# An eight-core transformer block: rope tables loaded earlier, one more norm part on VectorE, a later wait in the down products, no filler products before the FFN, and a new order list

### What is the reference?

```python
x = L0_attn_x                                   # (2, 1024, 512) f32
x = x + attention(layernorm(x))                 # 16 query heads, 4 key heads of 32, rope, causal, wo
x = x + ffn(layernorm(x))
# rope:  q * cos + rotate_half(q) * sin, the same for k
# ffn:   Wg, Wu (4096x512), Wd (512x4096): 4-bit codes through a table of 16 values,
#        times one scale for each block of 32
#        gate, up = xt @ Wg.T, xt @ Wu.T
#        gelu = tanh(0.798 * (gate + 0.0447 * gate**3)) * gate * 0.5 + gate * 0.5
#        out = (gelu * up) @ Wd.T
```

### Which lines change?

Five things change together. The transfer of the rope tables is issued ahead of that of w_q. VectorE norms parts 1 and 2 of the second norm (the two halves of tile 1), ScalarE only part 0 (tile 0), so GpSimd no longer computes the shift of tile 1. A set of down products runs its two high passes of both halves first, and only the low pass waits for the low part of the activations. The filler products go from 13 at the start, (12, 4, 0) behind the first three tiles and 6, 4, 1 between wo and the FFN to 18, (7, 0, 2) and 0, 0, 0. And `AT` has other slots for all kinds of work, with 83 slots in place of 71; `AFTER_A`, the slot from which two more PSUM banks join the ring, goes from 26 to 36.

```diff
-AFTER_A = 26
+AFTER_A = 36
 AT = {
...
-    "rope": (5, 7, 8, 14, 14, 19, 21, 27, 30, 33),
+    "rope": (17, 18, 20, 23, 24, 29, 32, 36, 49, 52),
...
-    "clip": (42, 44, 44, 48, 52, 52, 53, 55, 56, 58, 58, 58, 61, 61, 61, 63, 63, 65, 66, 66, 66, 67, 67, 67),
+    "clip": (51, 53, 55, 55, 57, 57, 57, 57, 58, 60, 60, 60, 62, 63, 63, 64, 64, 64, 71, 71, 71, 71, 71, 71),
...
-    "c_at_hi": (55, 57, 58, 59),
-    "c_at_lo": (68, 70, 70, 70),
+    "c_at_hi": (72, 75, 76, 76),
+    "c_at_lo": (75, 76, 77, 77),
...
-    "c_deviation": (69, 69),
+    "c_deviation": (75, 76),
...
-    "w_full": (31, 55, 66, 67, 68),
-    "w_high": (39, 47, 57, 57, 62),
-    "w_low": (60, 65, 67, 67, 69),
+    "w_full": (65, 71, 72, 74, 76),
+    "w_high": (60, 70, 74, 75, 76),
+    "w_low": (70, 72, 72, 72, 77),
 }
...
-        NORM_BY_VECTOR, NORM_BY_SCALAR = (1,), (0, 2)
+        NORM_BY_VECTOR, NORM_BY_SCALAR = (1, 2), (0,)
...
-        WARM_START, WARM_TILES, WARM_NORM, WARM_FIRST, WARM_SPLIT = 13, (12, 4, 0), 6, 4, 1
+        WARM_START, WARM_TILES, WARM_NORM, WARM_FIRST, WARM_SPLIT = 18, (7, 0, 2), 0, 0, 0
...
+            sp.dma_start(rope[:], rope_in).then_inc(rope_dma, 16)
             sp.dma_start(w_piece(w_raw, True), wq_in).then_inc(w_dma[True], 16)
-            sp.dma_start(rope[:], rope_in).then_inc(rope_dma, 16)
...
                 for t in at("c_deviation", s):
-                    inverse_deviation(t, c_veps, c_rstd, c_shift)
+                    inverse_deviation(t, c_veps, c_rstd)
+                    if t in [C_NORM[n][0] for n in NORM_BY_SCALAR]:
+                        mean_shift(t, c_rstd, c_shift)
...
             def down(i):
                 pe.wait_ge(w_lo_part, weight_order(i, 2) + 1)
-                pe.wait_ge(d_y_lo, i + 1)
+                pe.wait_ge(d_y_hi, i + 1)
                 for t in range(OWN_TILES):
-                    for e in range(2):
-                        for k, (a, b) in enumerate(((0, 0), (0, 1), (1, 0))):
-                            mm = pe.matmul(
-                                bank(6 + t), (act_hi, act_lo)[a][i % 2][:, e * OWN + t * P:e * OWN + (t + 1) * P],
-                                (dn_hi, dn_lo)[b][i % 2][:, e * D:(e + 1) * D],
-                                start=i == 0 and e == 0 and k == 0, stop=i == GROUPS - 1 and e == 1 and k == 2)
+                    passes = [(e, 0, b) for e in range(2) for b in range(2)] + [(e, 1, 0) for e in range(2)]
+                    for k, (e, a, b) in enumerate(passes):
+                        if t == 0 and k == 4:
+                            pe.wait_ge(d_y_lo, i + 1)
+                        mm = pe.matmul(
+                            bank(6 + t), (act_hi, act_lo)[a][i % 2][:, e * OWN + t * P:e * OWN + (t + 1) * P],
+                            (dn_hi, dn_lo)[b][i % 2][:, e * D:(e + 1) * D],
+                            start=i == 0 and k == 0, stop=i == GROUPS - 1 and k == len(passes) - 1)
```

More of the change, by code:

```diff
@@ L58 @@
 EARLY_ITEMS = 2
-AFTER_A = 26
+AFTER_A = 36
 EARLY = ((0, 0), (0, 1), (1, 0), (1, 1), (0, 2))
 AT = {
[L62 to L70, removed]
-    "rope": (5, 7, 8, 14, 14, 19, 21, 27, 30, 33),
[L72 to L100, removed]
-    "clip": (42, 44, 44, 48, 52, 52, 53, 55, 56, 58, 58, 58, 61, 61, 61, 63, 63, 65, 66, 66, 66, 67, 67, 67),
-    "pv": (18, 21, 21, 30, 30, 30, 35, 35, 35, 39, 42, 42, 45, 45, 47, 47, 51, 51, 51, 51, 53, 53, 57, 57, 57,
-        59, 59, 62, 62, 62, 62, 63, 63, 64, 64, 65, 67, 67, 67, 67),
-    "c_at": (61, 67, 70, 70),
-    "c_at_hi": (55, 57, 58, 59),
-    "c_at_lo": (68, 70, 70, 70),
-    "c_proj": (69, 70, 70, 70),
-    "c_x": (70, 70),
-    "c_deviation": (69, 69),
[L110 to L118, removed]
-    "w_full": (31, 55, 66, 67, 68),
-    "w_high": (39, 47, 57, 57, 62),
-    "w_low": (60, 65, 67, 67, 69),
@@ new lines @@
+    "stats": (1, 2, 2, 2, 19, 21, 21, 27),
+    "deviation": (0, 0, 0, 0, 2, 6, 10, 19),
+    "xn": (1, 3, 3, 4, 10, 15, 18, 21),
+    "xt": (0, 0, 1, 1, 5, 9, 11, 13),
+    "xt_hi": (3, 4, 5, 5, 15, 17, 20, 23),
+    "xt_lo": (2, 7, 11, 11, 24, 28, 30, 35),
+    "early": (0, 2),
+    "projection": (2, 2, 2, 2, 3, 10, 12, 14, 17, 21),
+    "v": (7, 7, 8, 8, 20, 22, 26, 29),
+    "rope": (17, 18, 20, 23, 24, 29, 32, 36, 49, 52),
+    "rotated": (1, 1, 3, 17, 18, 31, 32, 36, 42, 50),
+    "k_hi": (10, 13, 16, 19, 26, 31, 34, 37),
@@ new lines @@
+    "k_lo": (3, 7, 10, 22, 33, 34, 41, 52),
+    "k_transposed": (9, 9, 12, 13, 19, 25, 27, 32),
+    "k_stacked": (17, 20, 22, 22, 36, 37, 40, 44),
+    "q_hi": (20, 22, 38, 39),
+    "q_lo": (23, 31, 52, 52),
+    "q_transposed": (13, 15, 30, 36),
+    "q_stacked_even": (24, 27, 42, 43),
+    "q_stacked_odd": (34, 46, 57, 58),
+    "w_kv_hi": (0, 0, 0, 2),
+    "w_q_hi": (5, 5, 5, 5),
+    "w_kv_lo": (3, 7, 8, 8),
+    "w_q_lo": (15, 15, 16, 16),
+    "piece": (14, 15, 17, 20, 24, 25, 26, 27, 28, 29, 34, 35, 36, 37, 37, 38, 39, 39, 39, 42, 42, 42, 45, 45, 45,
+        45, 48, 48, 51, 55, 55, 55, 55, 56, 57, 57, 60, 61, 61, 61),
@@ new lines @@
+    "row_max": (46, 48, 50, 50, 53, 53, 53, 53, 56, 56, 57, 57, 58, 58, 58, 58, 58, 58, 58, 59, 60, 60, 60, 60,
+        62, 62, 63, 63, 64, 65, 65, 65, 65, 65, 66, 67, 67, 69, 69, 69),
+    "max_parts": (35, 50, 56, 56, 57, 61, 63, 70),
+    "max_transposed": (23, 27, 37, 38, 43, 52, 58, 66),
+    "max_stacked": (36, 39, 46, 47, 49, 51, 58, 64),
+    "out_sb": (46, 47, 49, 50, 61, 62, 74, 74),
+    "out_ps": (39, 48, 61, 64, 64, 76, 80, 81),
+    "scaled": (59, 64, 71, 72, 72, 75, 76, 76),
+    "neg_max": (58, 62, 65, 69),
@@ new lines @@
+    "key": (26, 26, 27, 30, 36, 37, 39, 39, 42, 42, 43, 45, 47, 47, 48, 48, 52, 52, 54, 54, 56, 56, 57, 57, 60,
+        61, 61, 62, 62, 64, 65, 67, 71, 71, 72, 72, 73, 73, 76, 76),
+    "exp": (37, 37, 42, 42, 45, 46, 47, 47, 47, 48, 48, 50, 50, 50, 50, 50, 51, 51, 51, 52, 54, 56, 57, 57, 57,
+        61, 61, 62, 62, 62, 64, 65, 65, 70, 70, 70, 71, 71, 72, 72),
+    "clip": (51, 53, 55, 55, 57, 57, 57, 57, 58, 60, 60, 60, 62, 63, 63, 64, 64, 64, 71, 71, 71, 71, 71, 71),
+    "pv": (27, 37, 37, 41, 41, 41, 43, 43, 43, 47, 47, 47, 53, 53, 53, 53, 56, 56, 56, 56, 56, 60, 60, 60, 62,
+        62, 67, 67, 70, 70, 71, 71, 72, 72, 72, 75, 77, 77, 79, 79),
@@ new lines @@
+    "c_at": (74, 80, 82, 82),
+    "c_at_hi": (72, 75, 76, 76),
+    "c_at_lo": (75, 76, 77, 77),
+    "c_proj": (81, 82, 82, 82),
+    "c_x": (77, 77),
+    "c_deviation": (75, 76),
+    "c_xn_act": (77,),
+    "c_xt": (82, 82, 82),
+    "c_xt_hi": (78, 80, 80),
+    "c_xt_lo": (77, 77, 79),
+    "c_xn": (77, 77),
+    "wo_hi": (25, 41, 48, 57),
+    "wo_lo": (32, 55, 62, 69),
+    "pack": (31, 33, 52, 75),
+    "unpack": (50, 51, 53, 64, 64, 64, 65, 68, 69, 70, 70, 72),
+    "w_full": (65, 71, 72, 74, 76),
@@ L554, in _, with inverse_deviation @@
             pool.tensor_copy(ident_r[:], ident[:]).then_inc(pool_consts, 1)
-            def inverse_deviation(n, veps_sem, rstd_sem, shift_sem):
+            def inverse_deviation(n, veps_sem, rstd_sem):
                 pool.wait_ge(veps_sem, n + 1)
@@ L559, in inverse_deviation, with mean_shift @@
                                    ALU.pow).then_inc(rstd_sem, 1)
+            def mean_shift(n, rstd_sem, shift_sem):
                 pool.wait_ge(rstd_sem, n + 1)
@@ L569, in phase_a @@
                                        ALU.add).then_inc(a_veps, 1)
-                    inverse_deviation(n, a_veps, a_rstd, a_shift)
+                    inverse_deviation(n, a_veps, a_rstd)
+                    mean_shift(n, a_rstd, a_shift)
                 for n in at("k_lo", j):
```

### What does the profiler show before the change?

How to read it: one execution, slowest core, us unless ns; L and a number is a source line. 1 busy time by engine, 2 the same in 40 slices (tenths; PEclk the granted TensorE clock), 3 DMA queues, 4 the chain that set the end, 5 groups by cost and what they waited for, 6 DMA issues and landing times.

```text
span 236.5 us, 4576 instructions; the slowest of 8 cores (235.2 to 236.5 us)
## 1 busy us (share of the span) xinstructions
PE 226.4 (96%) x1592; PEld 193.0 (82%) x1592; DVE 188.2 (80%) x352; ACT 165.2 (70%) x253; POOL 181.6 (77%) x195
## 2 busy tenths in 40 slices
PE   7798899999999999899999999999999999999994
PEld 2387789797766657699999999998999999999983
DVE  1479988888888966799999999999999999773332
ACT  2594979888658668589778877887798686663230
POOL 6418963773924737749999999999999999999830
PEclk9999999999999999999999999999999999999999
DMA  5994990000005022043145225513440410000002
GB/s 131 313 270 168 294 326 5 0 0 3 0 3 177 1 63 118 0 175 130 54 179 177 88 92 180 180 45 133 180 171 20 166 44 0 4 0 0 3 0 89
DMA packets 7350, 23.56 MB, mean 100 GB/s; under 512 B 800, under 2 KB 1184, under 8 KB 7072
## 3 DMA queue, kind: packets, MB, share of 16 engines
q1 hardware_dynamic: 7328, 23.27, 29.2%
HBM read 22.74 MB, written 0.52 MB: 98 GB/s over the span
## 4 chain that ended last, share of the span: by engine, by line
POOL 33%; issue 27%; PE 26%; DMA 5%; ACT 3%; DVE 2%; SPq 1%; POOLq 1%; DVEq 0%; ACTq 0%
POOL gu_lo L601 16%; POOL act_lo L661 7%; PE psum L1173 7%; POOL dn_lo L601 6%; DMA x_keys<-in_x_keys 5%; PE psum L1147 4%; PE psum L1129 4%; PE psum L1056 3%; PE psum L1118 1%; PE psum L1269 1%; PE psum L1066 1%; POOL k_nat L589 1%; PE psum L1200 1%; POOL probs L612 1%; PE psum L1191 1%
## 5 line engine op out<-in xcount | busy, mean ns | idle before, releaser
L601 POOL TENSOR_TENSOR gu_lo<-w,gu_hi 128x1024 fp32r<-128x1024 f32 x32 | 77.1, 2446 | 6.6 <-ACT gu_hi L734 6.6
L1056 PE MATMUL psum<-q_stacks,gu_hi 128*128 128x256 f32 x512 | 69.9, 278 | 0.0
L1056 PEld LDWEIGHTS psum<-q_stacks,gu_hi 128*128 128x128 f32 x512 | 64.7, 188 | 1.3
L734 ACT ACTIVATE gu_hi<-w 128x1024 fp32r<-128x1024 f32 x32 | 33.7, 1056 | 12.1 <-DVE w L941 11.4
L1056 PE MATMUL psum<-q_stacks,gu_lo 128*128 128x256 f32 x256 | 40.2, 277 | 0.0
L601 POOL TENSOR_TENSOR dn_lo<-w,dn_hi 128x1024 fp32r<-128x1024 f32 x16 | 39.1, 2444 | 0.8 <-ACT dn_hi L734 0.8
L941 DVE TENSOR_TENSOR w<-values,psum 128x1024 f32<-128x1024 fp8e5 x28 | 34.0, 1214 | 2.2 <-POOL gu_lo L601 1.1
L1056 PEld LDWEIGHTS psum<-q_stacks,gu_lo 128*128 128x128 f32 x256 | 34.2, 188 | 0.0
L749 ACT ACTIVATE probs<-psum 128x512 f32<-128x512 f32 (+1 forms) x40 | 20.7, 549 | 10.1 <-PE psum L1147 7.1
L1269 PE MATMUL psum<-dn_hi,act_hi 128*128 128x512 f32 x64 | 26.3, 411 | 0.2 <-POOL act_lo L661 0.2
L1269 PE MATMUL psum<-dn_hi,act_lo 128*128 128x512 f32 x64 | 25.3, 395 | 0.0
(11 more groups left out here) (124 smaller groups left out, 445.3 us busy)
## 6 DMA issues: line engine op xcount, KB each, us to landing
codes<-in_codes SPq DMA_DIRECT2D x16, 768.0 KB, 5.4
gu_s<-in_gu_scales SPq DMA_DIRECT2D x16, 256.0 KB, 3.7
x_keys<-in_x_keys SPq DMA_DIRECT2D x8, 256.0 KB, 9.5
w_raw<-in_wq SPq DMA_DIRECT2D x1, 1024.0 KB, 9.9
wo_raw<-in_wo SPq DMA_DIRECT2D x1, 1024.0 KB, 6.8
w_raw<-in_wkv SPq DMA_DIRECT2D x1, 512.0 KB, 6.0
x_own<-in_x_own SPq DMA_DIRECT2D x1, 512.0 KB, 11.5
rope<-in_rope SPq DMA_DIRECT2D x1, 320.5 KB, 10.8
```

The source lines that it names most:

```text
L601: pool.tensor_tensor(low_part_of(q, m), weight_slot(q, m)[:], f32(high_part(q, m)), ALU.subtract).then_inc(w_lo_part, 1)
L734: act.activation(high_part(q, m), weight_slot(q, m)[:], ACT.Copy).then_inc(w_hi_part, 1)
L1056: mm = pe.matmul(dst, lhs(a, c), rhs(b, c), start=k == 0 and c == 0, stop=k == len(passes) - 1 and c == DC - 1)
```

### What were the times without the change?

| | before |
|---|---|
| time, median of 3 (lowest to highest) | 238.10 us (238.07 to 238.48) |
| the profiled execution: time, span of its slowest core | 238.29 us, 236.5 us |
| spans of the eight cores | 235.2 to 236.5 us |
| granted TensorE clock | 1.000 on every core |
| busy: TensorE / VectorE / ScalarE / GpSimd | 226.4 / 188.2 / 165.2 / 181.6 us |
| HBM read | 22.74 MB, 98 GB/s over the span |

### Did it help?

The edit cost 0.65% of the run time.

| | before | after |
|---|---|---|
| time, median of 4 runs each (lowest to highest) | 238.15 us (238.07 to 238.48) | 239.81 us (239.68 to 240.03) |
| ratio after / before, 95% interval | | 1.0065 (1.005 to 1.008) |
| span of the slowest core in the profiled execution | 236.5 us (core 5) | 238.2 us (core 1) |
| mean granted TensorE clock of a core | 1.000 | 0.983 to 0.986 |
| last product of wo starts | 94.30 us | 92.93 us |

The kernel is 1.7 us slower. Attention ends 1.4 us earlier, but the first gate product comes 1.1 us later, and the first set of gate products is done 3.0 us later. From there on 1.3 us are given back. (The last four rows are of core 5 before and core 1 after.)

What follows compares the result with a forecast made beforehand. The prediction took TensorE to set the time in the FFN, with GpSimd also busy throughout. It summed 238.1 - 0.3 (tail) - 0.25 (norm) - 0.1 (fillers) - 0.3 (start and list) to about 237.1 us, range 234.6 to 240.0.

Steps and rivals of the forecast that it cites:

- VectorE norms both halves of tile 1: Second norm, before the FFN: VectorE ends its second part at 98.05 us, against ScalarE's 98.41; -0.35, counted as -0.25 us.
- No fillers: Between wo and the FFN: fillers stand mostly in TensorE's idle time, so dropping them was counted as -0.1 us.
- the rival: FFN start without fillers: clock falls to 1.2 GHz, costing 2.8 us, about 240 us; slower by over 0.2% given 0.30.
- Down products: FFN's sets of down products: -0.3 us at the last set, nothing won in the other sets.
- the tail: Last set of down products: four high products cover the wait for the low part, start 229.99 not 230.33 us; -0.3 us.
- In the other sets the low part is ready in time: Down products before the last set: no wait for the low part of the activations, so nothing is won.
- TensorE sets the time: FFN: TensorE, busy for all 40 us of the stretch shown and almost without a gap, bounds the time.
- Start and list: Kernel start and attention: rope tables earlier, w_q later, new list reorders attention; -0.3 us, uncertain by 1.5 us either way.

### Why was the prediction wrong?

I forecast 237.1 us, faster; the kernel took 239.81 us against 238.15 us before, slower. The main cause is two costs between wo's product and the FFN, a stall of VectorE's norm (1.7 us) and a fall of TensorE's clock (1.95 us), that together outweigh what the rest of the change gives. Both were isolated, by the time from the start of wo's last product to ScalarE's reading of the first gate products, a stretch in which the granted clock was otherwise 1.00 (medians of eight cores): 8.03 us before, 12.01 us after; 10.06 us with the fillers put back into the changed kernel; 8.39 us with the fillers and a GpSimd wait that keeps the norm clear; 9.70 us with that wait and no fillers. With both costs gone the kernel took 252.2 us, 1.3 us less than the kernel before beside it (253.6 us, both with a lower clock in the FFN).

**VectorE norms both halves of tile 1: forecast -0.25 us, the step that failed.** I took the 0.41 us that VectorE's part had before and put a second of the same length behind it: the cost of the first part was the term that failed. It took 2.42 us. With the shift of tile 1 gone, GpSimd goes from the reciprocal deviation straight to its 2.34 us subtraction for the down weights, which started at 96.25 us, 0.06 us ahead of VectorE's part, and VectorE's part ended 0.14 us behind it. That GpSimd holds it is shown by the wait: with GpSimd's subtraction put behind the norm parts, both parts took 0.74 us together, not 2.75. And this part of the change alone, made in the old kernel with its fillers kept, gave the same 2.42 us and lengthened the stretch to the first gate products from 8.03 to 9.59 us. The shift that the change removed had been a guard: before, it stood between the deviation and the subtraction, VectorE started 0.06 us ahead of it, and the 0.40 us were the shift's. That fits the Trainium skill, "SBUF — State Buffer", section "Who interferes with whom": in its two-port modes VectorE uses a pair of SBUF ports that it shares with GpSimd, whoever starts first has the pair for the whole instruction, and the other is blocked until then; it counts `tensor_scalar` among the VectorE instructions that can take the pair. By that rule the trace agrees in both directions: VectorE 2.42 us behind GpSimd, and GpSimd's one-column shift 0.40 us behind VectorE against 0.26 to 0.27 us alone.

**No fillers: forecast -0.1 us, with the fall of the clock as the rival at +2.8 us; the second step that failed.** The rival came true. I had counted the fillers as work in idle time, which they were: with the stall removed, the first gate product started 5.08 us behind wo's last one without them and 5.20 us with them, the 0.1 us of the forecast. But they also kept the clock up. Without them TensorE ran four transposes between 93.3 and 98.8 us, the granted clock fell from 1.00 to 0.50, the 1.2 GHz level, on all eight cores, and the first set of gate products took 5.4 us in place of 3.5 us on the slowest cores. Fillers put back alone kept the clock at 1.00 on every core and shortened the stretch from wo's last product to the first gate products by 1.95 us (12.01 to 10.06); with the stall removed they are worth 1.3 us there (9.70 to 8.39). The fall doesn't need the stall: with the stall removed and no fillers it came all the same. The rival had the right mechanism, and its 2.8 us were too large. Fillers are no guarantee: in the old kernel with the norm part alone changed, and its fillers kept, one core of eight fell to 0.50 for 3.4 us in its first gate products. The Trainium skill, "TensorE: Matmul & The Clock Gate", section "What's actually happening", says that the array's default is the throttled state and that activity releases it; the trace agrees, 0.50 after the gap and 1.00 again behind some microseconds of dense products.

**Down products: forecast -0.3 us in the tail and nothing in the other sets.** The tail was right: from the start of the last but one set to that of the last it was 3.14 us before and 2.80 us after. "In the other sets the low part is ready in time" was wrong, and with it "TensorE sets the time" in the FFN. GpSimd, also busy for the whole stretch, made a low part every 8.36 us in both kernels; where TensorE doesn't wait, its sets come every 8.27 us. Before, each set waited for the low part ahead of its first product, so TensorE followed GpSimd. After, only the low pass waits, and TensorE could run ahead by about 0.1 us a set until the four high products no longer covered it. From ScalarE's reading of the first gate products to the end it took 134.2 us before and 132.9 us after (medians of eight cores), and 134.2 us again on four cores at a clock of 1.00 with the old order put back: 1.3 us in place of the 0.3 us of the forecast.

**Start and list: forecast -0.3 us.** Wo's last product came 1.3 us earlier (median of eight cores, 93.72 to 92.42 us), though not all of that need be the list: in the old kernel with the norm part alone changed, its list otherwise kept, it came at 92.97 us. Nor does all of it arrive: with norm and fillers as before, the first gate products were done 8.7 us behind wo's last product, against 8.0 us. In the trace of the kernel after VectorE's product of the first down weights takes 3.17 us (1.22 us before) beside GpSimd's subtractions for the gate and up weights, and VectorE adds wo's second product to x 0.89 us behind wo's last product and not 0.43 us. That this is what takes the 0.7 us is argued from the trace and was not isolated, and neither was the order of the two loads or the fillers at the start.

The sum, of medians over the eight cores: -1.30 (wo's last product earlier) + 1.67 (stall) + 1.95 (clock) + 0.36 (the rest of the way from there to the first gate products, 8.39 against 8.03 us) - 1.3 (down products and the rest of the FFN) = +1.4 us; the median span of a core went from 235.9 to 237.2 us, +1.3 us. On the slowest core the clock fell last, and its way to the first gate products was another 0.4 us longer (12.42 us), which makes the +1.7 us measured.

### What carries over to other kernels?

Before a small step is taken off GpSimd, look at what stands behind it in GpSimd's queue and at what VectorE starts at the same moment: here 0.06 us decided whether a 0.4 us instruction took 2.4 us. A filler product in idle time cost 0.1 us here for eleven of them; it is to be judged by the granted clock of the stretch behind it, not by the gap it stands in. Where two engines are both busy for a whole stretch, compare the distances between their starts: here 8.36 us of GpSimd against 8.27 us of TensorE told which one set the pace, and the busy time did not. A wait moved to the first product that needs the data lets the faster engine run ahead once, here by about 0.9 us in all, and no further.

### What did the runs show of the hardware that I had not expected?

TensorE's busy time stays full when its clock halves; only the number of products in a stretch (6 against 11 in one microsecond) and the granted clock tell.

The clock can be lost in another way. On one die, with fillers in every kernel, the granted clock stayed at 0.998 or more in all 6 runs of the changed kernel with the old down order (and in 6 of 7 of the kernel before, 0.993 on one core in the seventh), while the two kernels with the new order (15 runs, with and without the stall) had 0.985 to 0.988 over the whole span in nearly all of them: 0.81 from about 109 to 125 us in the profiled one, then 1.00 again. In the two exceptions (without the stall) two cores of that die stayed at 0.998 to 1.00, and took 232.5 to 234.0 us where the same cores took 234.2 to 235.6 us in the other four runs. The Trainium skill, "TensorE: Matmul & The Clock Gate", section "Seeing it yourself", tells of a peak-current limit that takes a whole die to 13/16 of the clock under dense products and holds it while the load lasts. The level agrees (0.81); the rest doesn't on this die, where the load went on and the clock came back, and where two of its cores were spared in two executions. What sets it off, and whether the new down order does so by its density, stays open: it did not fall in the kernel after on the first chip (1.00 from 106 us on).
